# Mixing a low-rank product into the last setup block, and spreading sign passes and merges of the first pair

## The diff under test

Three lists of work are put into another order. On the matrix engine the last W0 block leaves the loop; low-rank step k - 3 follows its step k from k = 3 on, and `y_parts(0)` comes after low-rank step 5 instead of step 3. On ScalarE sign passes 2 and 3 of pair 0 go ahead of the last block's `p_hi`, passes 4 to 7 between the low-rank, exponent, gate and x3 copies, and 8 and 9 ahead of `x3_move(0, 1)`. On VectorE merges 0 and 1 go between `pick_low`, `low_lower` and `route_top`, and merges 3 and 4 ahead of `a_lo(1)`.

```diff
--- before.py
+++ after.py
@@ -422,8 +422,6 @@
             for c in range(3):
                 ins = hi(m0_hi[0][:, :, RL * c:RL * c + RL], bw_raw[:, :, :], scale=0.5)
             ins.then_inc(m0_hi_ok, 1)
-            p_hi(KT - 1, 1)
-
             def y_hi(t, b, ps):
                 act.wait_ge(y_done, 2 * t + b + 1)
                 hi(yt[:, :, 0, y_cols(b)], in8(ps)).then_inc(y_hi_ok, 1)
@@ -440,6 +438,9 @@
             act.wait_ge(tables_ok, TABLES)
             to_sign(0, 0)
             to_sign(0, 1)
+            to_sign(0, 2)
+            to_sign(0, 3)
+            p_hi(KT - 1, 1)
             y_hi(0, 0, r2)
             y_hi(0, 1, r1)
             act.wait_ge(m2_used, KT)
@@ -501,23 +502,23 @@
                 for s in range(3) if more else ():
                     to_sign(t + 1, s)
 
-            to_sign(0, 2)
-            to_sign(0, 3)
             low_hi(0)
+            to_sign(0, 4)
             exponent(0)
+            to_sign(0, 5)
             gt_upper(0)
             a_hi(1)
-            to_sign(0, 4)
+            to_sign(0, 6)
             x3_copy(0, 0)
-            to_sign(0, 5)
+            to_sign(0, 7)
             x3_move(0, 0)
             x3_copy(0, 1)
             y_hi(1, 0, r2)
             y_hi(1, 1, r1)
-            to_sign(0, 6)
-            to_sign(0, 7)
+            for s in range(8, 10):
+                to_sign(0, s)
             x3_move(0, 1)
-            for s in range(8, STEPS):
+            for s in range(10, STEPS):
                 to_sign(0, s)
             for s in range(3):
                 to_sign(1, s)
@@ -726,18 +727,22 @@
                     merge(t + 1, s)
 
             pick_low(0)
+            merge(0, 0)
             low_lower(0)
+            merge(0, 1)
             route_top(0)
             route_gates(0)
-            merge(0, 0)
+            merge(0, 2)
             gt_lower(0)
             make_g(1)
+            merge(0, 3)
+            merge(0, 4)
             a_lo(1)
-            for s in range(1, 6):
+            for s in range(5, 8):
                 merge(0, s)
             y_lo(1, 0, r2)
             y_lo(1, 1, r1)
-            for s in range(6, STEPS):
+            for s in range(8, STEPS):
                 merge(0, s)
             merge(1, 0)
             merge(1, 1)
@@ -792,12 +797,18 @@
                     setup_step(1, next(ahead), True)
             for k in ahead:
                 setup_step(1, k, True)
-            with pe.Fori(1, KT // 2) as i2:
+            def setup_ready(i):
+                pe.wait_ge(m0_lo_ok, i + 1)
+                pe.wait_ge(p_lo_ok, 3 * (i - 1))
+
+            with pe.Fori(1, KT // 2 - 1) as i2:
                 for j in range(2):
-                    pe.wait_ge(m0_lo_ok, 2 * i2 + j + 1)
-                    pe.wait_ge(p_lo_ok, 3 * (2 * i2 + j - 1))
+                    setup_ready(2 * i2 + j)
                     for k in range(KT):
                         setup_step(j, k)
+            setup_ready(KT - 2)
+            for k in range(KT):
+                setup_step(0, k)
 
             def low_rank_step(k):
 
@@ -950,14 +961,19 @@
                     back_group(t, n)
 
 
-            pe.wait_ge(m0_lo_ok, KT + 1)
-            pe.wait_ge(p_lo_ok, 3 * (KT - 1))
+            setup_ready(KT - 1)
             for k in range(KT):
+                setup_step(1, k)
+                if k == 3:
+                    pe.wait_ge(m0_lo_ok, KT + 1)
+                    pe.wait_ge(p_lo_ok, 3 * (KT - 1))
+                if k >= 3:
+                    low_rank_step(k - 3)
+            low_rank_step(KT - 3)
+            pe.wait_ge(p_lo_ok, 3 * KT)
+            y_parts(0)
+            for k in range(KT - 2, KT):
                 low_rank_step(k)
-                if k == 3:
-                    pe.wait_ge(ident_ok, 2)
-                    pe.wait_ge(p_lo_ok, 3 * KT)
-                    y_parts(0)
             pe.wait_ge(b2_lo_ok, 1)
             iteration(0)
             with pe.Fori(1, PAIRS - 1) as t:
```

## The computation

```python
def _L0_cond_ref(x, labeler_index, W, lora_A, lora_B_w):      # x + this
    base = jnp.einsum('bsi,oi->bso', x, W)
    low = jnp.einsum('bsi,bir->bsr', x, lora_A[labeler_index])
    return base + jnp.einsum('bsr,or->bso', low, lora_B_w) * LORA_SCALING     # 16 / 32
def _L1_cond_ref(x, weights, condition):                      # x + this
    return jnp.einsum('bct,bcd->bdt', x, weights[condition])
def _L2_cond_ref(x, language_ids, W, Wr, A, B):               # x + this
    base = jnp.einsum('btd,od->bto', x, W)
    logits = jnp.einsum('btd,ed->bte', x, Wr) + one_hot(language_ids)[:, None] * LANG_BIAS
    topw, topi = jax.lax.top_k(logits, 2)
    weights = jax.nn.softmax(topw, axis=-1)
    gates = jnp.sum(jax.nn.one_hot(topi, E) * weights[..., None], axis=-2)
    h = jnp.einsum('btd,erd->bter', x, A)
    return base + 2.0 * jnp.einsum('bter,bte,eor->bto', h, gates, B)
def _L3_cond_ref(hidden_states, W, b, coeff, mask):           # x + this
    output = jnp.einsum('bsi,oi->bso', hidden_states, W) + b
    sign = (2 * mask - 1).astype(hidden_states.dtype)
    return output + jnp.einsum('bsi,bio->bso', hidden_states, sign) * coeff[:, None, None]
```

## The kernel as it stood

| | |
|---|---|
| median of 3 runs (lowest to highest) | 642.84 us (642.12 to 642.93) |
| profiled execution, its own time / its span | 641.93 us / 640.1 us |
| granted TensorE clock | 1.00 |
| busy: PE / VectorE / ScalarE / GpSimd | 631.5 / 450.4 / 468.6 / 13.6 us |
| share of the chain that ended last: PE / ScalarE / DMA | 96% / 2% / 1% |
| DMA from 130 to 165 us of the span | 379 to 393 GB/s |

### Its profile

How to read it: one execution, slowest core, us unless ns; L and a number is a source line. 1 busy time by engine, 2 the same in 40 slices (tenths; PEclk the granted TensorE clock), 3 DMA queues, 4 the chain that set the end, 5 groups by cost and what they waited for, 6 DMA issues and landing times.

```text
span 640.1 us, 13073 instructions
## 1 busy us (share of the span) xinstructions
PE 631.5 (99%) x4222; PEld 437.5 (68%) x4222; DVE 450.4 (70%) x699; ACT 468.6 (73%) x740; POOL 13.6 (2%) x25
## 2 busy tenths in 40 slices
PE   8999999998999999999999999999999999999997
PEld 7999999863757575757474747474747474748473
DVE  5722212389978787878787878787878787878774
ACT  5422113489888888888879797979797979797973
POOL 3200000200000000000000000000000000000000
PEclk9999999999999999999999999999999999999999
DMA  8511050999697969796979797979797979797950
GB/s 329 159 63 37 33 188 21 337 372 384 234 342 263 355 251 346 258 355 253 347 260 350 257 343 265 343 265 331 277 341 267 336 273 332 276 328 280 338 220 33
DMA packets 89521, 170.26 MB, mean 266 GB/s; under 512 B 9763, under 2 KB 14755, under 8 KB 89507
## 3 DMA queue, kind: packets, MB, share of 16 engines
q1 hardware_dynamic: 89218, 169.69, 75.1%
q10 hardware_dynamic: 288, 0.40, 0.3%
HBM read 161.67 MB, written 8.39 MB: 266 GB/s over the span
## 4 chain that ended last, share of the span: by engine, by line
PE 96%; ACT 2%; DMA 1%; issue 1%; DVE 0%; ACTq 0%; POOL 0%; POOLq 0%
PE d L897 32%; PE c L859 26%; PE r L779 8%; PE r L836 8%; PE c L779 5%; PE c L873 3%; PE r L823 3%; PE d L779 3%; PE turn_ps L881 3%; ACT w_right L435 2%; PE c L871 1%; PE r L868 1%; DMA m_raw<-in_w 1%; PE c L897 1%; PE c L806 0%
## 5 line engine op out<-in xcount | busy, mean ns | idle before, releaser
L435 ACT ACTIVATE w_right<-mask_right,minus_c,twice_c 128x512 f32<-128x512 int32 x256 | 188.1, 804 | 0.0
L435 ACT ACTIVATE w_left<-mask_left,minus_c,twice_c 128x512 f32<-128x512 int32 x256 | 185.6, 803 | 0.1
L626 DVE TENSOR_TENSOR w_right<-w_right,q_raw 128x1024 f32<-128x1024 f32 x128 | 154.1, 1223 | 36.8 <-ACT w_right L435 36.7
L859 PE MATMUL c<-pv_hi,yt 128*128 128x448 f32 (+1 forms) x512 | 163.9, 386 | 0.0
L626 DVE TENSOR_TENSOR w_left<-w_left,q_raw 128x1024 f32<-128x1024 f32 x128 | 154.7, 1221 | 7.3 <-ACT w_left L435 6.4
L897 PE MATMUL d<-w_right,x3t 128*64 128x512 f32 (+1 forms) x512 | 112.7, 587 | 3.1 <-DVE w_right L626 3.1
L897 PE MATMUL d<-w_left,x3t 128*64 128x512 f32 (+1 forms) x512 | 115.2, 592 | 0.0
L859 PEld LDWEIGHTS c<-pv_hi,yt 128*128 128x128 f32 x512 | 96.2, 188 | 17.3
L859 PE MATMUL c<-pv_lo,yt 128*128 128x512 f32 (+1 forms) x256 | 97.3, 380 | 0.0
L897 PEld LDWEIGHTS d<-w_right,x3t 128*64 128x64 f32 x512 | 36.0, 137 | 77.1 <-issue 54.4
L897 PEld LDWEIGHTS d<-w_left,x3t 128*64 128x64 f32 x512 | 33.9, 136 | 57.5 <-issue 47.5
(11 more groups left out here) (112 smaller groups left out, 687.5 us busy)
## 6 DMA issues: line engine op xcount, KB each, us to landing
mask_left<-in_mask SPq DMA_DIRECT2D x128, 512.0 KB, 6.8
mask_right<-in_mask SPq DMA_DIRECT2D x128, 512.0 KB, 8.7
x_in<-in_x SPq DMA_DIRECT2D x16, 512.0 KB, 6.3
out_x<-out_sb SPq DMA_DIRECT2D x31, 256.0 KB, 4.8
a_raw<-in_labelers SPq DMA_DIRECT2D x32, 128.0 KB, 4.2
q_raw<-in_w3t SPq DMA_DIRECT2D x8, 512.0 KB, 5.2
m_raw<-in_m2ext SPq DMA_DIRECT2D x7, 580.0 KB, 9.4
m_raw<-in_w SPq DMA_DIRECT2D x6, 512.0 KB, 3.2
```

The source lines that it names most:

```text
L435: ins = nc.scalar.activation(slot(s, False)[:, b, :], slot(s)[:, b, :], ACT.Identity, scale=twice_c[:, bass.ds(2 * q + b, 1)], bias=minus_ ...
L626: nc.vector.tensor_tensor(slot(s, False), slot(s, False), wide, ALU.add).then_inc(w_ok, 1)
L859: ins = mm(c_ps[h][:, 0:n_cols], yt[:, k, a, :], b[:, k, cols], start=(k == 0 and n == 0), stop=False)
```

## Expected

The prediction took the matrix engine as setting the pace, busy without a gap from the last W0 block to pair 0's back end. 642.84 - 2.84 (two passes moved) + 0.2 (seams) = 640.2 us, between 639.4 and 641.8.

## On the chip

The kernel needs nearly the same time, 0.35% more.

The changed kernel took 645.12 us (median of 7 runs, 643.51 to 647.18), against 642.68 us (641.75 to 643.12) for the kernel before in the same comparison. The ratio is 1.0035, 95% interval 1.0024 to 1.0047: slower by a third of a per cent, where 640.2 us had been forecast.

The account below looks back on a forecast made before the run.

Parts of the forecast that it names:

- the sum: Whole kernel: 642.84 us less 2.84 us at pair 0's end plus 0.2 us for seams gives 640.2 us.
- a gain of 2.84 us: Pair 0's back end: six ScalarE passes, not eight, after x3's second move; last slice 2 x 1.42 us earlier.
- two seams: Two low-rank steps (2.18 us) just cover last block's eviction (2.05) and y split (1.97); 0.1 us allowed each.
- The path to the other side: Sign pass 4's mask 3 us or more late: exponent, gates, matrix engine wait, covers fail; about 644.5 us; slower 0.04.
- mixing by itself brings nothing: Last W0 block: mixing in the low-rank product alone gives about zero, since nothing waits there now.

## Review

### Why the prediction was wrong

**The main cause.** The kernel became slower, 645.12 against 642.68 us, because the change puts a sign pass ahead of the router's exponent on ScalarE, and that pass waits for a mask that is still being loaded. In the changed kernel ScalarE stood 5.3 us for the mask, the exponent was computed at 132.4 us instead of 126.8, and TensorE waited 3.7 us for the gated columns. With passes 4 to 15 alone put back to their old places, and the rest of the change kept, the ratio to the kernel before went from 1.0035 to 0.9998 (643.26 against 643.24 us); with these passes alone moved, in the old kernel, it was 1.0043 (645.45 us).

**The step that failed: the sum has no term for the pass ahead of the exponent.** The forecast added a gain of 2.84 us and 0.2 us for two seams, and so took the moved passes as free at their new places. It named a late mask, but priced it at nothing in the sum and gave "slower" a chance of 4%, without setting the mask's arrival against the time when the exponent is due, although the trace of the kernel before shows both. The timeline of the load queue in the kernel before:

```profile
120.70 1.05 SPq L295 DMA_DIRECT2D q_raw<-in_w3t  x2
123.08 0.87 SPq L253 DMA_DIRECT2D a_raw<-in_labelers  x2
123.99 2.05 SPq L259 DMA_DIRECT2D mask_left<-in_mask  x4
```

The lookup of the tile `mask_left` in the same trace, 120 to 135 us:

```profile
DMA to landing us min/median/max: 6.5/8.1/9.3
```

And its timeline of ScalarE, 120 to 150 us:

```profile
124.13 0.28 ACT L370 ACTIVATE low_t<-r 128x128 fp32r<-128x128 f32 x1 [1.03 <-PE r L843]
126.84 0.30 ACT L471 ACTIVATE ex<-top 128x1 f32<-128x1 f32 x1 [2.43 <-DVE top L655]
```

The first of these four masks is issued at 123.99 us and none lands in under 6.5 us, so not before 130.5 us; the new place of the pass was at about 124.4 us, right after `low_hi`, and the exponent was due at 126.84. A pass of 1.5 us could not be done before 132.0 us, 5.2 us too late for it. In the changed kernel the exponent came at 132.38 us; TensorE was 1.25 us late there already, so that it was due at 126.84 + 1.25 = 128.1 us and came 4.3 us late, of which 3.8 us reached TensorE. Idle time of an engine says when it is free, not that its input is there.

**The path to the other side was named rightly, and its chance was far too low.** The prediction described just this (the pass held by its mask, the exponent and the gates behind it) with 644.5 us; measured were 645.12 us. That the two numbers are near is in part luck: no working is given for 644.5 us, it counts on `y_parts` and `v_step` losing their cover as well, which did not happen, and it has no term for the clock.

**The gain was sized rightly.** Two of the eight passes that ScalarE did in a row at the end of pair 0 were moved away, at 1.42 us each, which was to bring 2.84 us. TensorE made up 2.82 us there in the changed kernel. With three of the four masks loaded earlier and the passes in the same places, so that the exponent did not wait for a mask, the whole kernel took 640.64 us against 643.24: 2.6 us by the medians, 2.1 us by the ratio of 0.9968.

**The seams of the mixing were sized rightly.** The forecast allowed 0.1 us each for two places where the mixing leaves TensorE only two low-rank steps of cover. `y_parts` waited 0.2 us, with the last block's eviction ending just ahead of it, and `v_step` did not wait for the y split. That mixing by itself brings nothing held too: with it, and the passes in their old places, the ratio was 0.9998.

**What both the sum and the other side lacked was the clock.** Beside the wait, the stretch from the gated transpose to the first turn of x3 took 1.6 us longer (5.70 against 4.09 us), at a granted clock of 0.66 from 135 to 140 us. So the late mask cost 3.83 + 1.61 = 5.4 us and the two moved passes gave 2.8 us back. The other 1.25 us in the two traces are 0.2 us of seam and 1.0 us of slow first matmuls in that one execution, which the traces of the three other variants and of the kernel before do not have; whether the change makes them more frequent was not tested.

The Trainium skill, "Perfetto Trace Analysis", section "Tensor Engine Instruction (MATMUL, LD_WEIGHTS)", says that ScalarE, VectorE and GpSimd are strictly first in, first out. The trace agrees: the exponent's input was written by 128.04 us, and it ran at 132.38, right behind the pass.

**Why the earlier start of the w3 loads did not help the masks.** The mixing brought the first w3 load from 110.30 to 104.90 us, but mask 4 from 123.99 to 124.63 (the 1.0 us of slow first matmuls is in both). The load queue takes its work in order too: x and the layer 1 weights only after `y_parts`, which the mixing puts two low-rank steps later, the last two w3 tiles only after the last low-rank steps, then the labelers, then mask 4. From the load of x at 118.00 the chain runs through this queue's own instructions to 124.63.

### What to carry to other kernels

Before work is moved forward into an engine's idle time, read two times from the trace of before: when its input lands (issue time plus time to landing), and when the most urgent instruction behind it is due. If the first plus the work is later than the second, the move is a stall on the critical path, however idle the engine looks. Where a move is worth its gain, move the load first: with three of four masks loaded into slots that were already free, passes at the same places (in the order 5, 6, 7, 4) turned a loss of 0.35% into a gain of 0.32%.

### What the runs showed of the hardware

One wait of TensorE of 3.7 us was followed by a granted clock of 0.66 from 135 to 140 us (the wait ended at 134.46 us), and one of 4.3 us, which ended at 133.95 us, by 0.69 in the same stretch. The stretch after the first took 1.6 us longer than in the kernel before, on top of the wait.

Of five executions profiled, one had its first product's matmuls at 0.85 us a pair where the others had 0.51 or 0.52 us, before any changed instruction: 1.0 us of the span. The 17 runs of the kernel before on one chip spread from 641.94 to 643.79 us, with none between 642.20 and 642.93; whether that gap is the same lag is not shown. So a single pair of traces should not be asked about differences of 1 us until such a lag has been located.
